# Embedding stage: product padded from 65 to 128 partitions, gather indices copied for four batches at once

**Trace summary.** How to read it: one execution, slowest core, us unless ns; L and a number is a source line. 1 busy time by engine, 2 the same in 40 slices (tenths; PEclk the granted TensorE clock), 3 DMA queues, 4 the chain that set the end, 5 groups by cost and what they waited for, 6 DMA issues and landing times. The chain is left out here.

```text
span 4039.9 us, 63192 instructions
## 1 busy us (share of the span) xinstructions
PE 3681.0 (91%) x15663; PEld 2373.0 (59%) x15663; DVE 3291.2 (81%) x4512; ACT 2104.9 (52%) x4289; POOL 2330.0 (58%) x2899
## 2 busy tenths in 40 slices
PE   8994999999999999729999999999999999998598
PEld 7883565655556565415555555555555555565487
DVE  5554577767777676769999999999999999997597
ACT  2211666666666666644445544445545545444464
POOL 5521333232333323228888888888888888765463
PEclk9996999999999999969999999999999999999799
DMA  3321143343433434350011110111101111201784
GB/s 108 117 73 61 49 79 80 68 90 65 79 80 71 88 64 79 71 135 24 23 42 31 36 36 21 48 35 31 42 19 44 31 42 32 30 0 15 229 289 165
DMA packets 651718, 275.04 MB, mean 68 GB/s; under 512 B 549089, under 2 KB 589682, under 8 KB 651634
## 3 DMA queue, kind: packets, MB, share of 16 engines
q1 hardware_dynamic: 638834, 253.17, 24.8%
q10 hardware_dynamic: 8704, 16.78, 1.5%
q0 software_dynamic: 4096, 4.20, 0.6%
HBM read 137.75 MB, written 136.32 MB: 68 GB/s over the span
## 5 line engine op out<-in xcount | busy, mean ns | idle before, releaser
L1286 ACT ACTIVATE scan_S<-scan_S,scan_alpha 128x256 f32<-128x256 f32 x2048 | 790.1, 448 | 863.2 <-DVE scan_Sq L1353 628.3
L1209 POOL TENSOR_TENSOR scan_uk<-scan_u,scan_qk 128x512 f32<-128x512 f32 x1024 | 1106.7, 1102 | 84.4 <-POOL scan_u L1199 79.4
L1463 PE MATMUL scan_S<-scan_uk,scan_ident 128*128 128x512 f32 x2048 | 1026.4, 616 | 93.2 <-POOL scan_uk L1209 60.5
L1475 PEld LDWEIGHTS scan_p_o<-scan_Sq,scan_ident 128*128 128x128 f32 x4096 | 778.9, 190 | 322.9 <-issue 243.1
L1475 PE MATMUL scan_p_o<-scan_Sq,scan_ident 128*128 128x256 f32 x4096 | 967.5, 379 | 0.0
L1343 DVE TENSOR_TENSOR scan_Sk<-scan_S,scan_qk 128x1024 f32<-128x1024 f32 x512 | 626.2, 1223 | 29.5 <-PE scan_S L1463 24.8
L1463 PEld LDWEIGHTS scan_S<-scan_uk,scan_ident 128*128 128x128 f32 x2048 | 344.4, 189 | 513.0 <-POOL scan_uk L1209 408.6
L1347 DVE TENSOR_REDUCE scan_r<-scan_Sk 128x64 f32<-128x1024 f32 x512 | 627.0, 1225 | 19.6 <-issue 1.1
L1353 DVE TENSOR_TENSOR scan_Sq<-scan_S,scan_qk 128x1024 f32<-128x1024 f32 x512 | 621.3, 1214 | 2.0 <-PE scan_S L1463 2.0
L924 PE MATMUL lay_p_y<-lay_w,lay_hid 128*128 128x256 f32 x2048 | 457.2, 381 | 33.0 <-ACT lay_hid L829 33.0
L924 PEld LDWEIGHTS lay_p_y<-lay_w,lay_hid 128*128 128x128 f32 x2048 | 384.1, 190 | 98.3 <-issue 45.9
(11 more groups left out here) (211 smaller groups left out, 4621.0 us busy)
## 6 DMA issues: line engine op xcount, KB each, us to landing
scratch_qkv<-lay_conv_out SPq DMA_DIRECT2D x384, 128.0 KB, 3.4
scan_qk<-scratch_qkv SPq DMA_DIRECT2D x128, 256.0 KB, 2.8
scratch_residual<-emb_x SPq DMA_DIRECT2D x64, 256.0 KB, 2.0
lay_res<-scratch_residual ACTq DMA_DIRECT2D x32, 512.0 KB, 4.5
scratch_hidden<-lay_h SPq DMA_DIRECT2D x32, 512.0 KB, 3.7
scratch_gate<-lay_gate SPq DMA_DIRECT2D x32, 512.0 KB, 4.6
scan_v<-scratch_qkv SPq DMA_DIRECT2D x64, 256.0 KB, 3.7
scratch_o<-scan_o SPq DMA_DIRECT2D x64, 256.0 KB, 4.6
```

Source lines behind the costliest of these rows:

```text
L1209: nc.gpsimd.tensor_tensor(uk[x][:, gs], us, over_d(1, slot, at, t), ALU.mult).then_inc(uk_ready[x], 1)
L1286: last = nc.scalar.activation(S[x][:, g], S[x][:, g], ACT.Copy, scale=alpha[:, x * GC + g, bass.ds(n, 1)])
L1463: last = nc.tensor.matmul(S[x][:, bank * 2:bank * 2 + 2].rearrange("p g e d -> p (g e d)"), ident[:], uk[x][:, bank * 2:bank * 2 + 2].rear ...
L1475: last = nc.tensor.matmul(p_o[slot][:, 0:2 * G * DH], ident[:], Sq[:, slot, e].rearrange("p t g d -> p (t g d)"), start=(e == 0), stop=(e ...
```

**Old kernel.**

| | us |
|---|---|
| median of three runs | 4044.07 |
| profiled execution | 4041.8 |
| its span | 4039.9 |
| 64 batches of the embedding, on TensorE | about 20 to 254 |
| TensorE busy, 40 to 100 and 100 to 200 us | 60.00 and 100.00 |
| GpSimd busy, 100 to 200 us | 55.58 |
| VectorE, four operations of all 64 batches | 44.2 + 43.4 + 9.6 + 44.4 |
| granted TensorE clock, 20 to 300 us | 1.00 |
| DMA share, 100 to 200 us | 0.39 |

**Reference program.**

```python
real = freq_real_w[tokens]                # 64 x 256 tokens, 32 modes
imag = freq_imag_w[tokens]
w = jax.nn.softplus(mode_weights)
real, imag = real * w, imag * w
c, s = jnp.cos(phase_offset), jnp.sin(phase_offset)
freq_feat = jnp.concatenate([real * c - imag * s, real * s + imag * c], axis=-1)   # 64 features
x = freq_feat @ fte_w + fte_b             # 64 -> 256
x = x * jnp.cos(pp) + jnp.roll(x, 1, axis=-1) * jnp.sin(pp)
residual = x
x_ft = jnp.fft.rfft(xb, axis=2, norm='ortho')   # then the lowest 32 modes are mixed
...
```

**Patch.** The product takes all 128 partitions: those from 65 on are zeros in both operands, set once before the loop. The load of the bias row waits for that fill. GpSimd copies the indices of four batches with one instruction, into two halves used in turn.

```diff
-        weights = s.sb("weights", [F + 1, D])
+        weights = s.sb("weights", [P, D])
-        id_slot = s.sb("id_slot", [P, FLY, TH], INT32)
+        id_slot = s.sb("id_slot", [P, SLOTS, FLY * TH], INT32)
-        rows_t = s.sb("rows_t", [F + 1, FLY, T])
+        rows_t = s.sb("rows_t", [P, FLY, T])
...
+                sp.wait_ge(padded, 1)
                 sp.dma_start(weights[F:F + 1, :], d["fte_bias"].rearrange("(a n) -> a n", a=1)).then_inc(loaded, 16)
...
+                nc.gpsimd.memset(rows_t[F:P], 0.0).then_inc(ones_set, 1)
+                pool.wait_ge(ones_set, 1)
                 nc.gpsimd.memset(rows_t[F:F + 1], 1.0).then_inc(ones_set, 1)
                 pool.wait_ge(loaded, 12 * 16)
-                pool.wait_ge(ones_set, 1)
-
-                def gather(b, slot):
+                pool.wait_ge(ones_set, 2)
+
+                def copy_ids(i, half):
+
+                    pool.wait_ge(rows_turned, done((i - 1) * FLY - 1))
+                    nc.gpsimd.tensor_copy(id_slot[:, half], ids[:, bass.ds(i * (FLY * TH), FLY * TH)]).then_inc(ids_copied, 1)
+                    pool.wait_ge(ids_copied, i + 1)
+
+                def gather(b, half, slot):
 
                     pool.wait_ge(rows_turned, done(b - FLY))
-                    nc.gpsimd.tensor_copy(id_slot[:, slot], ids[:, bass.ds(b * TH, TH)]).then_inc(ids_copied, 1)
-                    pool.wait_ge(ids_copied, b + 1)
                     pool.sem_inc(gather_gate, 1)
                     for c in range(TH):
+                        n = slot * TH + c
                         pool.indirect_dma_start(rows[:, slot, c], None, d["table"],
-                                                bass.IndirectOffsetOnAxis(id_slot[:, slot, c:c + 1], axis=0))\
+                                                bass.IndirectOffsetOnAxis(id_slot[:, half, n:n + 1], axis=0))\
                             .then_inc(gathered[slot], 16)
 
-                turns(pool, [(gather, 0)], B, FLY)
+                with pool.Fori(0, B // FLY // SLOTS) as k:
+                    for half in range(SLOTS):
+                        copy_ids(k * SLOTS + half, half)
+                        for slot in range(FLY):
+                            gather((k * SLOTS + half) * FLY + slot, half, slot)
...
+                nc.vector.memset(weights[F:P], 0.0).then_inc(padded, 1)
...
-                pe.wait_ge(ones_set, 1)
+                pe.wait_ge(ones_set, 2)
```

More of the change, by code:

```diff
@@ L133, in embed_and_transform @@
         ones_set = s.sem("ones_set")
+        padded = s.sem("padded")
         v_step, a_step = s.sem("v_step"), s.sem("a_step")
```

**Forecast.** TensorE was taken to bound the embedding at 3.66 us a batch; filling its product would leave GpSimd the bound at 2.8. 64 x (3.66 - 2.8) = 55 us off gave about 3990 us, range 3970 to 4047.

**After the run.** New time over old: 0.9851, so faster.

The kernel takes 3981.82 us (median of 5, 3981.11 to 3985.31) against 4042.59 us for the kernel before in the same comparison: ratio 0.9851, interval 0.9839 to 0.9863, so 60.8 us less. The profiled execution took 3981.82 us, its span 3979.8 us.

The account below looks back on a forecast made before the run.

Parts of the forecast that it names:

- TensorE bounds the stage before: In the embedding, TensorE is busy 100% of the time from 40 to 200 us, at 3.66 us a batch.
- its sum: TensorE's embedding batch: four product records of 0.48 us, eight transform records of 0.23 us and two turns, said to agree with 3.66.
- The stage goes at half rate though the clock column reads 1.00: Embedding: TensorE looks half rate; 256 columns take 0.48 us against 0.22 in the layers, though the granted clock reads 1.00.
- The emptiness holds the rate down: Embedding product: 65 of 128 partitions hold TensorE at the low rate; filling them cuts its batch to 2.3 us.
- the open step: Whether the product's partition count affects TensorE's rate in the embedding; no effect, with the time staying at 4044 us, got 0.3.
- The prediction's alternative: Embedding product: the emptiness only makes the 65-partition form slow, 0.48 us a record against 0.22; no separate chance given.
- GpSimd is the bound afterwards, at 2.8 us a batch: Embedding after the change: one copy in four batches leaves GpSimd 2 x 1.27 + 0.99 / 4 = 2.8 us.
- GpSimd's own batch before the change: Embedding: two gathers of 0.97, a gap of 0.3 behind each, a copy of 0.18 and 0.81 waiting, about 3.5 us.
- the 64 x 0.86 = 55 us: Embedding's saving, 64 x (3.66 - 2.8) = 55 us, all on the path, less a microsecond or two for a slow start.
- The feared cost of the fills at the start: Before the embedding loop: two fills in series and the waiting bias load add some 2 us to the start.
- the slower case: Embedding: TensorE keeps its rate, fills add some 2 us, closer gathers delay stores and mixing weights 6 us; 4053 us, slower 0.06.

**Why the prediction was right.**

**The main cause.** In the kernel before, TensorE ran the whole embedding at its lower rate, 1.2 GHz, although it was never idle: half of its product's array was empty, and its transform streams only 96 columns. Filling the product took it to 2.4 GHz for nearly all its work in the stage (mean granted clock 0.98 from 30 to 180 us). The number that shows it is that of an instruction the change leaves alone: the transform's busy time fell from 119.4 to 70.8 us. And with the product left at 65 partitions and the transform widened from 96 to 128 columns, the kernel took 3980.22 us, as fast as with the change (3981.82), against 4041.15 for the kernel before beside it. So the empty half of the product is not a cost of its own; it is one of two things, with the transform's short streams, of which changing either was enough. What exactly the rate follows is not shown.

**TensorE bounds the stage before: right, but its sum does not agree as the prediction says.** It was busy 100% of the time, at 3.66 us a batch on average. The three terms that were said to add up to this are 4 x 0.48 + 8 x 0.23 + 0.63 for the turns, about 4.4 us: the records of different groups overlap, and busy times of groups can't be added. The distance from one product to the next is 3.79 us; 3.66 holds the first batches, gathered ahead. With the index copies alone the kernel took 4040.73 against 4040.7 us, and GpSimd turned its freed time into 86.0 us of waiting for turned rows.

**The stage goes at half rate though the clock column reads 1.00: right, and the column misleads.** The signs were the sizes: 0.48 us of busy time a record for 256 columns where the layers need 0.22, and more time for 96 columns (0.23 us) than the mixing needs for 128 (0.13). When 40 full multiplies were put ahead of the loop, the clock rose, fell at 26 us, and the column read 0.50 for the rest of the stage, with product records of 634 ns against 635 before the change. In the kernel before, the column reads 1.00 all the way to 300 us; that no change was recorded in the stage would explain it. The Trainium skill, page "TensorE: Matmul & The Clock Gate", section "What's actually happening", has the slow state as the default, which activity releases. This case agrees on the start: with 128 partitions too, the first four product records took 2.07 us, and from 26 us on 1.03. It also shows that being busy is not enough: in the kernel before TensorE was busy for all of 40 to 200 us and stayed slow. The same page, section "Seeing it yourself", warns that the trace's clock events can't be fully trusted and should be cross-checked; the 1.00 beside 635 ns is such a case.

**The emptiness holds the rate down: right for this change, though not the emptiness alone; it was the open step, with 0.65 for a faster kernel.** The fill alone, with an index copy for each batch as before, gave 4011.4 us against 4040.7. The whole change with a fill to 96 partitions gave 3978.75 us, so with the transform as it is 65 is too few and 96 enough. The prediction's alternative, that the 65-partition form itself is slow, is out: at the high rate four of its records take 1.03 us, exactly what the 128-partition form takes. The product does not decide alone: with it at 128 partitions but the transform cut to 64, TensorE ran from 47 to 110 us at a granted 1.00 and from 120 to 200 us at 0.50; with it at 65 and the transform's columns widened, the stage was fast.

**GpSimd is the bound afterwards, at 2.8 us a batch: right, with some luck in the number.** It is 2.85 us. Counted as the trace shows them, four batches have eight gathers of 0.97 us, seven gaps of 0.3 and one copy with its wait of 0.99, which makes 2.71 us a batch; the prediction had a gap too many, and gathers with a mean of 1.00 us made up for it. The second half of the change, the copies for four batches, is worth 30 us only because of the first: 4011.4 us without it, 3981.8 with. With the whole change TensorE waits 26.7 us for gathered rows, and GpSimd only 9.0 us for turned ones. Without the copies TensorE waited 51.6 us, and its mean granted clock from 30 to 180 us was 0.92 instead of 0.98; whether that took a part in the 30 us was not tried.

**Two terms were off, without harm to the total.** GpSimd's own batch before the change was put at 3.5 us, with a gap of 0.3 us behind each gather; only the gap between the two exists when a copy follows, which makes 3.23 us by the same rows, and 3.36 us was measured with the fill alone. And the 64 x 0.86 = 55 us left out the end of the stage: with TensorE slow, the last gather was followed by 23.7 us of work up to the mixing, with TensorE fast by 12.9. The last gather starts 51.8 us earlier and this tail is 10.8 shorter, which is why the time fell by 60.8 and not by 54. Both errors show in the fill without the copies: 4034 us was expected and 4011.4 came. The feared cost of the fills at the start was small: the first product starts at 20.7 us against 20.3, where the slower case had some 2 us.

**What to carry to other kernels.**

Compare the time of a TensorE record with one of the same columns and type elsewhere in the same trace before believing the clock column: a stage that is 100% busy with short or half-empty multiplies can run at half rate. If it does, try filling the operands with zeros or widening a multiply. Filling adds no columns; widening costs time on paper. Here filling the product took some 40% off the busy time of the product (122.7 to 72.5 us) and of the transform (119.4 to 70.8 us). Then look for the next bound in the same stage: half of this gain was in hiding one GpSimd wait that before was worth 0.0 us.

**What was unexpected in the hardware.**

- Near the border the rate depends on the past. With the transform cut to 64 partitions, TensorE ran slow up to 46 us, fast to 117 us, fell behind one wait of 1.46 us, and stayed slow for nearly 90 us of gapless work, all with the same instructions.
- Filling 65 partitions up to 96 does as much as filling to 128 (3978.75 and 3981.82 us, measured in different comparisons, against 4040.7 and 4042.59).
- At the high rate, the number of partitions does not change the time of the product's records: their median is 379 ns with 65 partitions (in the run with the wide transform), with 96 and with 128. The transform cut to 64 partitions is another matter: its eight records took 1.06 us up to the next instruction, against 0.86 with 128. What lies behind that wasn't tried.
- Some gathers on GpSimd got longer when they followed each other closely, up to 1444 ns, which took the mean from 966 to 1004 ns; most did not (median 966 ns before, 945 after). What lies behind that wasn't tried.
